# Four graph layers on one core: node rows, aggregates and results moved two blocks per transfer instead of one

### What does this kernel compute?

```python
def _L0_gnn_ref(...):
    ...
    agg = jax.ops.segment_sum(edge_feat, edge_dst, num_segments=n)
    agg = agg * (1.0 / np.sqrt(NUM_NEIGHBORS))
    ms = agg[:, :MUL0 + MUL1]
    mv = agg[:, MUL0 + MUL1:].reshape(n, MUL0 + MUL1, 3)
    c_s, c_v = _lin(ms, mv, W2_s, W2_v, node_attr)
    conv = jnp.concatenate([c_s, c_v.reshape(n, -1)], axis=1)
    sc = jnp.concatenate([sc_s, sc_v.reshape(n, -1)], axis=1)
    angle = 0.1 * (ms @ W3) * node_attr * (1.0 / np.sqrt(MUL0 + MUL1))
    cos, sin = (jnp.cos(angle), jnp.sin(angle))
    return cos * sc + sin * conv

x = _layernorm(x + _L0_gnn_ref(x, node_vec1, edge_attr_4, edge_attr_8, ...), axis=-1)
x = _layernorm(x + _L1_gnn_ref(x, node_vec1, src, dst, ...), axis=-1)
x = _layernorm(x + _L2_gnn_ref(x, node_vec1, ...), axis=-1)     # conv scaled by a mean and an alpha
x = _layernorm(x + _L3_gnn_ref(x, node_vec1, node_vec1_n2, node_vec1_n3, ...), axis=-1)   # two groups
```

### Which lines change?

The 50,000 nodes, padded to 51,200, are cut into 50 double blocks with eight consecutive rows per partition in place of 100 blocks with four. A load or a store moves a double block: 5,120 bytes in a run per partition (5,184 for aggregates, 10,240 in the fourth layer). Loads wait for the store of the pair of slots, and the store of blocks b and b+1 is issued at ScalarE's step b+5, once both are normalized. Waits on single slots become waits on the pair's first slot. The computation still goes block by block.

```diff
-                xrows = xtab[l].rearrange("(b p t) c -> b p (t c)", p=P, t=BT)
-                arows = (agg if l < 3 else agg3).rearrange("(b p t) c -> b p (t c)", p=P, t=BT)
+                xrows = xtab[l].rearrange("(b p t) c -> b p (t c)", p=P, t=2 * BT)
+                arows = (agg if l < 3 else agg3).rearrange("(b p t) c -> b p (t c)", p=P, t=2 * BT)
...
                 def node_loads(b, k, turn):
-                    if not isinstance(b, int):
-                        b = sp.snap(b)
-
-                    wait(sp, stored[k], node_slot(l, k, turn - 1) * 16)
-                    alone(sp, passed["sp"])
-                    sp.dma_start(xn[:, k], xrows[bass.ds(b, 1)].rearrange("o p c -> (o p) c")).then_inc(x_in[k], 16)
-                    sp.dma_start(abuf[:, k].rearrange("p t c -> p (t c)"),
-                                 arows[bass.ds(b, 1)].rearrange("o p c -> (o p) c")).then_inc(a_in[k], 16)
-
-                steps(sp, 0, NBLK, NODE_STEADY, node_loads, NRING)
+
+                    for c in (0, 2, 4, 6):
+                        wait(sp, stored[c], node_slot(l, c, turn - 1) * 16)
+                        alone(sp, passed["sp"])
+                        at = b * (NRING // 2) + c // 2
+                        if not isinstance(b, int):
+                            at = sp.snap(at)
+                        sp.dma_start(xn[:, c:c + 2].rearrange("p r c -> p (r c)"),
+                                     xrows[bass.ds(at, 1)].rearrange("o p c -> (o p) c")).then_inc(x_in[c], 16)
+                        sp.dma_start(abuf[:, c:c + 2].rearrange("p r t c -> p (r t c)"),
+                                     arows[bass.ds(at, 1)].rearrange("o p c -> (o p) c")).then_inc(a_in[c], 16)
+                        if isinstance(b, int) and b * NRING + c + 2 >= NBLK:
+                            break
+
+                for turn in range(1):
+                    node_loads(turn, 0, turn)
+                with sp.Fori(0, NBLK // NRING - 1) as i:
+                    node_loads(i + 1, 0, i + 1)
+                node_loads(NBLK // NRING, 0, NBLK // NRING)
...
                 def pair_loaded(b, k, turn):
                     gp.wait_ge(attr_copied, node_count(l, b + 1))
-                    for n in range(2):
-                        gp.wait_ge(a_in[k + n], node_slot(l, k + n, turn) * 16)
+                    gp.wait_ge(a_in[k], node_slot(l, k, turn) * 16)
...
-                        pe.wait_ge(x_in[k], node_slot(l, k, turn) * 16)
+                        pe.wait_ge(x_in[k - k % 2], node_slot(l, k - k % 2, turn) * 16)
...
-                orows = to.rearrange("(b p t) c -> b p (t c)", p=P, t=BT)
+                orows = to.rearrange("(b p t) c -> b p (t c)", p=P, t=2 * BT)
 
                 def node_copies(b, k, turn):
-                    if within(b, STORE_LAG, NBLK + STORE_LAG):
-                        kk, tt = back(k, turn, STORE_LAG, NRING)
-                        done = b - STORE_LAG
-                        if not isinstance(b, int):
-                            done = act.snap(done)
+                    if k % 2 and within(b, STORE_LAG + 1, NBLK + STORE_LAG):
+                        kk, tt = back(k, turn, STORE_LAG + 1, NRING)
+                        if isinstance(b, int):
+                            done = (b - STORE_LAG) // 2
+                        else:
+                            done = act.snap(turn * (NRING // 2) + (k - STORE_LAG - 1) // 2)
                         act.wait_ge(normed, node_count(l, b - STORE_LAG))
                         alone(act, passed["act"])
-                        act.dma_start(orows[bass.ds(done, 1)].rearrange("o p c -> (o p) c"), xn[:, kk]).then_inc(stored[kk], 16)
+                        act.dma_start(orows[bass.ds(done, 1)].rearrange("o p c -> (o p) c"),
+                                      xn[:, kk:kk + 2].rearrange("p r c -> p (r c)")).then_inc(stored[kk], 16)
...
-    gate_rows = below(marks).reshape(NBLK, P, BT * 3).transpose(1, 0, 2).reshape(P, NBLK * BT * 3)
+    gate_rows = below(marks).reshape(NBLK // 2, P, 2 * BT * 3).transpose(1, 0, 2).reshape(P, NBLK * BT * 3)
```

More of the change, by code:

```diff
@@ L451, in node_loads @@
                 def node_loads(b, k, turn):
-                    if not isinstance(b, int):
-                        b = sp.snap(b)
-                    wait(sp, stored[k], node_slot(l, k, turn - 1) * 16)
-                    alone(sp, passed["sp"])
-                    sp.dma_start(xn[:, k], xrows[bass.ds(b, 1)].rearrange("o p c -> (o p) c")).then_inc(x_in[k], 16)
-                    sp.dma_start(abuf[:, k].rearrange("p t c -> p (t c)"),
-                                 arows[bass.ds(b, 1)].rearrange("o p c -> (o p) c")).then_inc(a_in[k], 16)
-                steps(sp, 0, NBLK, NODE_STEADY, node_loads, NRING)
-            for k in range(NRING):
+                    for c in (0, 2, 4, 6):
[15 more added lines that the diff above has]
+                node_loads(NBLK // NRING, 0, NBLK // NRING)
+            for k in range(0, NRING, 2):
                 sp.wait_ge(stored[k], 16 * 4 * node_uses[k])
@@ L607, in gate_and_add @@
                     gp.wait_ge(gates_ready, gates_count(b))
-                    gp.wait_ge(a_in[k], node_slot(l, k, turn) * 16)
+                    gp.wait_ge(a_in[k - k % 2], node_slot(l, k - k % 2, turn) * 16)
                     alone(gp, passed["gp"])
@@ L795, in node_products @@
                             if l == 1:
-                                pe.wait_ge(a_in[kk], node_slot(l, kk, tt) * 16)
+                                pe.wait_ge(a_in[kk - kk % 2], node_slot(l, kk - kk % 2, tt) * 16)
                             else:
@@ L921, in node_copies @@
                         act.wait_ge(gates_ready, b + (2 * NBLK + 1))
-                        act.wait_ge(a_in[k], node_slot(l, k, turn) * 16)
+                        act.wait_ge(a_in[k - k % 2], node_slot(l, k - k % 2, turn) * 16)
                         alone(act, passed["act"])
@@ L1172, in inverse_count @@
                 def inverse_count(b, k, turn):
-                    for n in range(2):
-                        dve.wait_ge(a_in[k + n], node_slot(l, k + n, turn) * 16)
+                    dve.wait_ge(a_in[k], node_slot(l, k, turn) * 16)
                     alone(dve, passed["dve"])
```

### What does the profiler show before the change?

One profiled execution on the slowest core, in us unless ns is written; L12 is line 12 of the kernel. 1 busy time (PEld: TensorE's weight loads), 2 busy tenths in 40 slices (PEclk: granted clock), 3 DMA queues, 4 the chain that ended last, 5 costly groups with the idle time before them and its releaser, 6 DMA issues. The chain is left out here.

```text
span 4403.6 us, 103936 instructions
## 1 busy us (share of the span) xinstructions
PE 3582.5 (81%) x27044; PEld 3334.1 (76%) x27044; DVE 2924.3 (66%) x10747; ACT 2189.3 (50%) x5797; POOL 2567.4 (58%) x3126
## 2 busy tenths in 40 slices
PE   0699995445456999999989999888879999976775
PEld 0699995444446999987769999766679999965665
DVE  0577774666655666668866666577756666678888
ACT  0244443344443444447764444466655555567777
POOL 0477775555555777730017777543446666578887
PEclk9999997676767999999999999999989999989889
DMA  8522223444444555558862222377732222167775
GB/s 365 191 63 62 59 55 117 149 146 152 150 151 153 174 175 175 167 176 297 297 205 63 61 59 55 100 252 251 247 114 74 74 70 65 45 228 251 252 250 212
DMA packets 469539, 682.78 MB, mean 155 GB/s; under 512 B 212839, under 2 KB 285503, under 8 KB 465673
## 3 DMA queue, kind: packets, MB, share of 16 engines
q1 hardware_dynamic: 333546, 389.79, 28.7%
q0 software_dynamic: 75376, 125.21, 9.7%
q10 hardware_dynamic: 60512, 166.57, 9.5%
HBM read 391.37 MB, written 314.78 MB: 160 GB/s over the span
## 5 line engine op out<-in xcount | busy, mean ns | idle before, releaser
L524 POOL DMA_INDIRECT aggregates<-arena,meta x784 | 793.3, 1012 | 445.5 <-issue 238.7
L937 ACT ACTIVATE arena<-arena,shift,rstd 128x160 f32<-128x160 f32 x1600 | 697.2, 507 | 302.1 <-DVE shift L1197 299.6
L704 PE MATMUL bank<-same_all,msg 128*98 (+1 forms) x6272 | 754.8, 274 | 0.0
L515 POOL DMA_INDIRECT xg<-x_after,meta x588 | 575.8, 979 | 276.3 <-issue 255.3
L704 PEld LDWEIGHTS bank<-same_all,msg 128*98 128x98 f32 x6272 | 712.3, 166 | 0.0
L803 PEld LDWEIGHTS bank<-sc_cols,nT 128*128 128x128 f32 x2400 | 370.6, 227 | 440.1 <-issue 439.9
L803 PE MATMUL bank<-sc_cols,nT 128*128 128x128 f32 (+1 forms) x2400 | 380.4, 311 | 335.3 <-ACT nT L917 335.3
L871 ACT ACTIVATE w<-bank 1x162 f32<-1x162 f32 (+1 forms) x784 | 257.2, 328 | 788.9 <-PE bank L737 779.1
L737 PE MATMUL bank<-w,arena 98*128 98x32 f32 (+1 forms) x4704 | 626.3, 270 | 0.0
L737 PEld LDWEIGHTS bank<-w,arena 98*128 98x128 f32 x4704 | 588.1, 192 | 0.0
L1255 DVE SCALAR_TENSOR_TENSOR arena<-bank,attr,arena 128x160 f32<-128x160 f32 x1600 | 519.7, 378 | 79.7 <-PE bank L803 21.0
(11 more groups left out here) (142 smaller groups left out, 6919.8 us busy)
## 6 DMA issues: line engine op xcount, KB each, us to landing
arena<-aggregates SPq DMA_DIRECT2D x300, 324.0 KB, 4.0
x_after<-arena ACTq DMA_DIRECT2D x300, 320.0 KB, 3.5
arena<-x_after SPq DMA_DIRECT2D x300, 320.0 KB, 3.6
aggregates<-zeros SPq DMA_DIRECT2D x100, 640.0 KB
same_all<-aggregates SPq DMA_DIRECT2D x100, 640.0 KB, 5.1
aggregates<-same_all ACTq DMA_DIRECT2D x4, 8100.0 KB, 72.2
arena<-nodes SPq DMA_DIRECT2D x100, 320.0 KB, 2.9
out<-arena ACTq DMA_DIRECT2D x100, 320.0 KB, 3.9
```

Source lines behind the costliest of these rows:

```text
L515: gp.indirect_dma_start(xg[:, k % XGR, 4 + t * F:4 + (t + 1) * F], None, xtab[l], at).then_inc(gathered[k], 16)
L524: gp.indirect_dma_start(agg if l < 3 else agg3, at, tot[:, kk % TRING, t, 0:aw[l]], None, bounds_check=NP - 1, oob_is_err=False).then_inc( ...
L704: last = nc.tensor.matmul(bank[5 + t][0:MR, c * P:(c + 1) * P], msg[:, k2, t, c, :], same_all[:, bass.ds(here[t], P)], start=True, stop=True)
L937: last = nc.scalar.activation(row, row, ACT.Identity, bias=shift[:, kk, t:t + 1], scale=rstd[:, kk, t:t + 1])
```

### How fast was the old version?

| | before |
|---|---|
| median of 3 runs | 4399.21 us (4398.31 to 4400.37) |
| profiled execution | 4405.28 us, span 4403.6 us |
| PE / DVE / ACT / POOL busy | 81% / 66% / 50% / 58% |
| DMA moved | 682.78 MB, mean 155 GB/s |

### What was predicted before the run?

The prediction took the ring's later refill to set the pace: 4399 us plus 60, 75, 15 and 5 for second, first, third and fourth layers, minus 5 for saved issues, gave 4549; predicted 4550, 8 in 10 between 4430 and 4660.

### What happened to the run time?

Change in run time: +0.62%.

| | before | after |
|---|---|---|
| median | 4404.66 us (4398.31 to 4414.56, 10 runs) | 4432.73 us (4423.74 to 4439.87, 10 runs) |
| ratio, with 95% interval | | 1.0062 (1.005 to 1.0075) |
| span of the profiled execution | 4403.6 us | 4423.9 us |

The kernel became 28 us slower, 0.6%. The prediction had the direction and gave 150 us. By a bar of 2% the two times count as the same, for which the prediction gave 0.06, against 0.81 for slower.

The account below looks back on a forecast made before the run.

Parts of the forecast that it names:

- The main cause: Node stages' ring of slots: a slot, before refilled once its own block was stored, now waits for its pair's second block.
- the 60 forecast: Second layer: four blocks last 16.1 us, 4.0 a block, +0.7 each, about +60 us.
- the late refill sets the pace every four blocks: Second layer: 5.8 us from transposes to store plus about 10.3 for store and load make four blocks last 16.1 us.
- +75: First layer: longer waits for aggregates; +70 us if recurring every four blocks, +145 if every two; +75 taken.
- store, rows and aggregates in line: First layer: these transfers, one behind another, grow by some 2.9 us, adding to the angles' wait for the aggregates.
- ScalarE's saved issue: All node stages: 0.36 us saved every second block, at most 18 us a layer, no help where the ring waits; -5 in all.
- +15: Third layer's node stage: 15 us longer, as the slower pace there hides most of the cost.
- +5: Fourth layer's node stage: 5 us longer, as the slower pace there hides most of the cost.
- The view that longer runs bring no rate: DMA in the node stages: about 345 GB/s at full use with both run lengths, so no rate expected from longer runs.

### Why was the prediction right in direction and wrong in size?

- **The main cause held.** The prediction said that a slot refilled only once its pair is stored leaves the second layer's ring of eight too little time. The stage went from 326.8 to 364.0 us; with single transfers in that layer alone it took 327.0 us and the whole kernel 4383.69 us, under the 4406.93 us of the kernel before beside it; with ten slots and all transfers doubled it took 306.7 us. The slowdown is this one stage's wait for its rows (43.4 us of TensorE's idle time put down to the load behind the stage's first blocks, none before) with the slower clock behind it, not the DMA engines' work: their share fell from 0.87 to 0.72.
- **The second layer cost 37 us, not the 60 forecast: the step that failed is that the late refill sets the pace every four blocks.** The prices of that step were near. The prediction took 5.8 us from a block's transposes to the store and 10.3 us for the store and the load behind it, 16.1 us for four blocks. In the pairs that made TensorE wait these were 5.3 and 10.3 us in the mean, 15.6 us. But only 11 of 26 pairs in the middle of the stage waited. The refills of the others went out 3.6 us after the store, against 5.6 us, and came in time. Two terms that the prediction put at nothing came beside it. TensorE's granted clock stood at half behind 9 of the 20 waits, which were 2.0 to 3.7 us long, and the block there took 4.4 to 5.8 us: some 15.5 us more. And the blocks between the waits were not held to the old 3.30 us, many took 2.97 us. So 43.4 us of waits and 15.5 us of clock came out as 37.2 us. What made the other blocks shorter was not separated; with one small transfer more issued by ScalarE every second block the stage took 7.0 us longer, which is a part of it at most. The medians of all transfers, 3.5 us for a store and 4.3 us for a load, say nothing of this, as they mix both kinds of pairs. The Trainium skill, "DMA: Bandwidth & Descriptors", section "Anatomy of one DMA — SWDGE (gpsimd) path", gives about 2.0 us fixed and a variable part of bytes over 436 GB/s, for transfers issued by GpSimd; as an estimate by it, 320 KB more add 0.75 us. The trace agrees where little else is in flight: stores of the first layer, issued by ScalarE, land in 2.2 us before and 2.9 us after.
- **The first layer went the other way, -11 us where +75 was forecast: the step that failed is that the rest of the loop stays as it was.** A pair's angles, which GpSimd computes from the aggregates, let ScalarE go on to an earlier pair's last store; the store lets the load into its slots go out, and the load lets the next pair's angles start. The prediction let store, rows and aggregates in line grow by 2.9 us every four blocks. They grew by 2.5 us: from a pair's last store to the next angles it takes 8.98 us in the mean in place of 7.73. The doubled load costs 1.78 us of this more a pair, and the store's landing 0.53 us less, as before the last store of every second pair went out some 0.9 us behind a load of the other slot. What the prediction put at nearly nothing is the other half of the loop, from the angles to the last store, which went from 5.51 to 4.08 us a pair, some 71 us over the stage. ScalarE's halved issues are a part of it: with one small transfer issued again at each even step it took 4.47 us. The rest was not separated. With double loads and single stores the two halves were 8.19 and 4.88 us, and the stage took 639.0 us. The Trainium skill, "DMA: Bandwidth & Descriptors", section "Issuing engines are not separate DMA queues", says that transfers of all issuing engines run on the same 16 engines and interleave. The trace agrees: the slot of a ScalarE store that went out behind SyncE's load was refilled after 4.52 us, without one after 2.39 us.
- **ScalarE's saved issue was priced too low.** It was counted as 0.36 us every second block, at most 18 us a layer, and then taken as 5 us in all four. With one small transfer of 512 bytes issued again at each even step the first layer's stage rose by 16.5 us, 0.33 us an issue, the second by 7.0 us, and the kernel from 4432.73 to 4455.59 us, 23 us. So the ceiling was right in the first layer, and the 5 us were not.
- **The third layer went the other way too, -14.3 us for +15.** The prediction had this stage wait for the late refill too, and that step failed: of TensorE's idle time over the whole stage only 1.1 us is put down to a load. ScalarE's issues are not why it gained: with the extra ones it took 372.9 us against 374.7. With double loads and single stores it took 386.9, so the gain hangs on the doubled store. VectorE's wait for the aggregates of the pair ahead goes with it, 0.61 us a pair against 0.91. Through what a doubled store shortens the stage stays open.
- **The fourth layer came near:** +1.6 us for +5.
- **The direction stood on the second layer alone.** The forecast had all four layers slower. The first and third together became 25.3 us faster where 90 us more were forecast, so the sum kept its sign only because the one wait that was named right weighs more.
- **The view that longer runs bring no rate** was not tested by itself, and the rows speak against it. GB/s over the DMA share, the rate that full use would give, was 336, 345, 329 and 344 GB/s in the four stages before and 378, 365, 382 and 386 after, 6 to 16% more. The fullest stretch shows the least of it, 352 GB/s with doubled transfers and ten slots (317 GB/s at a share of 0.90). In none of these stretches were the engines full, so nothing here shows that the rate was worth time.

### What carries over to other kernels?

Count the blocks between a slot's release and its next use, and the landing times that must fit in between, before transfers are merged: a pair of slots is released with its second block, and that costs a whole block of lead where the ring is short. Judge each stage by itself, since the same merge cost 37 us in the second and gave 11 and 14 us in the first and third. Measure a wait in the pairs that wait and then count how many they are: 10.3 us held for 11 pairs of 26. Look at the granted clock behind the long ones, as it added 15.5 us to 43.4 us of waits. And where a wait closes a loop, add up the whole loop: in the first layer the merge lengthened the half that was priced by 1.25 us a pair and shortened the other by 1.43.

### What did the runs show of the hardware?

- A store of 640 KB landed in 3.5 us in the second layer where one of 320 KB took 4.2 us; with ten slots, at 317 GB/s, the 640 KB took 6.1 us. In the first layer, at some 150 GB/s, they took 2.9 and 2.2 us. The time to land followed what else was in flight more than the bytes. Within one stage it spread too: in the second layer a pair's refill went out 3.2 to 8.1 us after its store of 640 KB.
- A store issued 0.9 us behind a load from another engine's queue was followed by its refill 4.5 us later, against 2.4 us without.
- TensorE's clock made a wait dearer. Behind nine of the 20 waits in the second layer's stage, 2.0 to 3.7 us long, the granted clock was 0.50 to 0.73 over the next 3 us, and the block took 4.4 to 5.8 us in place of 2.97. Behind the other 11, of 0.5 to 2.5 us, it was 1.00. With single stores 41 waits of 46.5 us in all had two such blocks behind them, and 20 waits of 43.4 us had nine.
- Behind a transfer issued on ScalarE after its own normalizing, the next copy idled 0.78 us. What that cost depended on the stage: 50 more issues of only 512 bytes, each with its wait for the normalizing, cost 16.5 us in the first layer, 7.0 us in the second and nothing in the third.
- The ring's depth was a larger limit than any of this: with doubled transfers, two more slots took 128.6 us from the first layer's stage and brought the kernel from 4432.73 to 4247.12 us. What they would give with single transfers was not run.
